# The order of SP's DMA issues in an attention, with the row scatters one at a time

**Trace summary.** How to read it: one execution, slowest core, us unless ns; L and a number is a source line. 1 busy time by engine, 2 the same in 40 slices (tenths; PEclk the granted TensorE clock), 3 DMA queues, 4 the chain that set the end, 5 groups by cost and what they waited for, 6 DMA issues and landing times.

```text
span 1654.5 us, 37493 instructions
## 1 busy us (share of the span) xinstructions
PE 1426.7 (86%) x13953; PEld 619.8 (37%) x13953; DVE 1228.3 (74%) x1862; ACT 1141.7 (69%) x2373; POOL 493.5 (30%) x850
## 2 busy tenths in 40 slices
PE   5679999999998888499888989998989899899940
PEld 2324444444434554022222223222322225889840
DVE  6788888888872565799888889998998884342434
ACT  7628888888886555189887877997878877434421
POOL 5413343333334564101000003100223332342455
PEclk9959999999999999599998999999999999999975
DMA  4612211212113443301223221112001311778941
GB/s 135 201 69 73 71 57 53 70 47 74 60 40 104 116 128 121 109 12 60 110 112 117 102 88 42 42 49 87 29 34 53 129 46 35 236 212 252 279 122 57
DMA packets 130548, 158.34 MB, mean 96 GB/s; under 512 B 17600, under 2 KB 103616, under 8 KB 130112
## 3 DMA queue, kind: packets, MB, share of 16 engines
q1 hardware_dynamic: 121152, 130.78, 25.2%
q0 software_dynamic: 9216, 25.18, 4.4%
HBM read 90.90 MB, written 68.96 MB: 97 GB/s over the span
## 4 chain that ended last, share of the span: by engine, by line
PE 40%; DVE 7%; DMA 6%; issue 5%; SPq 4%; POOL 3%; ACT 2%; POOLq 0%; ACTq 0%; DVEq 0%
PE bank L637 13%; PE banks L621 8%; PE banks L594 5%; DVE row_max L672 5%; PE banks L1529 5%; PE banks L1519 5%; DMA q_work<-max_T 2%; POOL probs L1338 2%; DMA qk_parts<-parts 1%; DMA reciprocals<-sums_rcp 1%; SPq L499 1%; SPq L529 1%; ACT o_sums L730 1%; DMA sorted_in<-v_all,slots 1%; PE banks L1510 1%
## 5 line engine op out<-in xcount | busy, mean ns | idle before, releaser
L672 DVE TENSOR_REDUCE row_max<-banks 128x2 f32<-128x1024 f32 (+3 forms) x896 | 940.6, 1105 | 116.9 <-PE banks L594 82.2
L716 ACT ACTIVATE probs<-banks 128x512 f32<-128x512 f32 (+3 forms) x1792 | 872.9, 553 | 178.3 <-PE banks L621 158.4
L637 PE MATMUL bank<-probs,v_ones 128*32 128x256 f32 (+3 forms) x7168 | 546.0, 377 | 9.6 <-ACT o_sums L730 7.8
L594 PE MATMUL banks<-k_work,q_work 48*128 48x512 bf16 (+3 forms) x1792 | 370.1, 379 | 55.2 <-DVE row_max L672 40.0
L621 PE MATMUL banks<-q_work,k_work 51*128 51x512 bf16 (+3 forms) x1792 | 385.7, 374 | 31.0 <-DMA q_work<-max_T 26.5
L621 PEld LDWEIGHTS banks<-q_work,k_work 51*128 51x128 bf16 x1792 | 107.1, 93 | 399.8 <-ACT probs L716 300.8
L637 PEld LDWEIGHTS bank<-probs,v_ones 128*32 128x32 f32 x7168 | 144.4, 109 | 285.0 <-ACT probs L716 167.4
L756 POOL DMA_DIRECT2D heads_out<-o_sums x64 | 36.5, 570 | 482.9 <-ACT o_sums L730 482.9
L2097 ACT ACTIVATE rope<-banks,expert 128x256 f32<-128x256 f32 x184 | 72.2, 475 | 113.1 <-PE banks L1519 98.8
L777 POOL TENSOR_SCALAR_AFFINE_SELECT probs<-probs 128x256 f32<-128x256 f32 x256 | 104.1, 411 | 124.7 <-ACT probs L716 124.1
L594 PEld LDWEIGHTS banks<-k_work,q_work 48*128 48x128 bf16 x1792 | 91.0, 96 | 95.8 <-DVE row_max L672 73.5
(11 more groups left out here) (195 smaller groups left out, 1062.4 us busy)
## 6 DMA issues: line engine op xcount, KB each, us to landing
expert<-expert_rows SPq DMA_DIRECT2D x46, 578.0 KB
qk_parts<-parts SPq DMA_DIRECT2D x64, 256.0 KB, 3.4
heads_out<-o_sums POOLq DMA_DIRECT2D x64, 256.0 KB, 3.8
sorted_in<-front SPq DMA_DIRECT2D x21, 512.0 KB, 6.1
q_work<-qk_parts SPq DMA_DIRECT2D x64, 128.0 KB
k_work<-qk_parts SPq DMA_DIRECT2D x64, 128.0 KB
parts<-sorted_in SPq DMA_DIRECT2D x46, 128.0 KB
q_work<-qk_parts SPq DMA_DIRECT2D x64, 64.0 KB
```

The costliest lines, as they stand in the source:

```text
L594: last = pe.matmul(to[:, par, 0:width], q[r:r + M0, pair, qt * P:(qt + 1) * P], k[r:r + M0, pair, kh * G:kh * G + width], start=True, stop ...
L637: last = pe.matmul(bank[7][32 * j:32 * j + 32, c0 + part * w:c0 + (part + 1) * w], v_ones[i % QB][:, kt, j, :], prob_slots[:, (e + j) % RI ...
L672: dve.tensor_reduce(self.row_max[:, qt * self.nh // NQT, :, pair, qt % (NQT // self.nh), kh], self.buf_of("chunk", g, c)[:, :, 0:width], A ...
L716: act.activation(prob_slots[:, e % RING, 0:width], self.ring_bank("exp", e)[:, 0:width], ACT.Exp, scale=SCALE).then_inc(s["exps"], 1)
```

**Starting point.**

| | us |
|---|---|
| median of 3 runs | 1666.42 |
| the profiled execution | 1656.38 |
| its span | 1654.5 |
| PE busy | 1426.7 (86%) |
| DVE busy | 1228.3 (74%) |
| ACT busy | 1141.7 (69%) |
| POOL busy | 493.5 (30%) |
| PE idle before the score matmuls of L621, most of it for the DMA q_work<-max_T | 31.0, of it 26.5 |

**Reference program.**

```python
# block 1
x = x + block1(layernorm(x))        # causal attention, gelu feed-forward
# block 2, on layernorm(x)
scores = einsum('bhqd,bhkd->bhqk', q, k) / sqrt(HD)
attn = softmax(scores, axis=-1)
x1 = layernorm(x + (attn @ v) @ Wo + bo) * g1 + be1
topk_p, topk_i = top_k(softmax(x1 @ Wg + bg), 2)
h = gelu(einsum('bsd,edf->bsef', x1, W1) + b1)
y = einsum('bsef,efd->bsed', h, W2) + b2
moe_out = einsum('bse,bsed->bsd', comb, y)
out = layernorm(x1 + moe_out) * g2 + be2
```

**Patch.** SP's loop over the groups has a new order: the maxima of a group's second half, then row loads, sums and reciprocals, then a first place for other DMAs, the maxima of the next group's first half, and a second place. The fills go three to a place from group 0 on (before, six to a group from group 1), the weight copies two to a place from group 6 on (before, three to a group from group 0). The fronts of the first two batches run in groups 6 and 10 and the sort in group 11. In the first stage of scatters, each waits until the one before has landed (before, the one before that); the blocks are cut anew and end in group 14. VectorE's reciprocals come after a third of the group's units.

```diff
-ON_WAY = (2, 2, 2)
+ON_WAY = (1, 2, 2)
-FRONT_GROUP = tuple(HG * q + 2 * HG - 1 for q in range(FIRST))
+FRONT_GROUP = tuple(HG * q + 2 * HG - (2 if q < JOINED else 1) for q in range(FIRST))
 SORT_GROUP = FRONT_GROUP[JOINED - 1] + 1
...
-            def sp(self, sp, between=None, before=None):
+            def sp(self, sp, between):
                 self.sp_maxima(sp, 0, 0)
-                for i in range(NG - 1):
-                    if before:
-                        before(i)
+                for i in range(NG):
                     for h in range(1, self.nh):
                         self.sp_maxima(sp, i, h)
-                    self.sp_maxima(sp, i + 1, 0)
-                    if i + QB < NG:
-                        sp.wait_ge(self.s["scores"], (i + 1) * self.ne)
-                        self.load(sp, i + QB)
-                    if between:
-                        between(i)
+                    if 0 < i <= NG - QB:
+                        sp.wait_ge(self.s["scores"], i * self.ne)
+                        self.load(sp, i - 1 + QB)
                     if i % HG == 0 and i:
                         self.load_sums(sp, i // HG - 1)
                     if i % HG == 1 and i > 1:
                         self.store_reciprocals(sp, i // HG - 1)
-                for h in range(1, self.nh):
-                    self.sp_maxima(sp, NG - 1, h)
+                    between(i, 0)
+                    if i + 1 < NG:
+                        self.sp_maxima(sp, i + 1, 0)
+                    between(i, 1)
...
-                        if what == "unit" and i % HG == 1 and i > 1 and n == self.nu * 2 // 3:
+                        if what == "unit" and i % HG == 1 and i > 1 and n == self.nu // 3:
                             self.reciprocals(dve, i // HG - 1)
...
-        SCATTER_AT = ((0, 1, 0, 2), (0, 2, 2, 4), (1, 0, 4, 7), (1, 1, 7, 9), (1, 2, 9, 11), (2, 0, 11, 14), (2, 1, 14, ST))
+        SCATTER_AT = ((0, 1, 0, 1), (0, 2, 1, 3), (1, 0, 3, 6), (1, 2, 6, 8), (2, 0, 8, 11), (2, 2, 11, 13), (3, 0, 13, ST))
...
-        FILLS = -(-len(fills) // (FRONT_GROUP[0] - 3))
-        LATE_RUN, MADE_RUN = -(-len(late) // (NG - 2)), -(-len(made) // (NG - 4))
+        FILLS = -(-len(fills) // (2 * (FRONT_GROUP[0] - 1)))
+        LATE_RUN, MADE_RUN = -(-len(late) // (NG - 2)), -(-len(made) // (2 * (NG - 2 - FRONT_GROUP[0])))
...
-            def load_ahead(i):
-                for q in range(FIRST):
-                    if i == FRONT_GROUP[q] - 1:
-                        for k in range(HALVES):
-                            load_front(q, k)
-                if i == NG - 2:
+            def load_beside(i, point):
+                if point == 0 and i + 1 in FRONT_GROUP:
+                    for k in range(HALVES):
+                        load_front(FRONT_GROUP.index(i + 1), k)
+                place = 2 * i + point
+                if place == 0:
+                    sp.wait_ge(set_up, 2)
+                for to in fills[FILLS * place:FILLS * (place + 1)]:
+                    sp.dma_start(to, fill[:, 0:to.shape[1], :]).then_inc(zeroed, 16)
+                place -= 2 * FRONT_GROUP[0]
+                for to, src in made[MADE_RUN * place:MADE_RUN * (place + 1)] if place >= 0 else ():
+                    sp.dma_start(to, src).then_inc(rows_made, 16)
+                if (i, point) == (NG - 2, 1):
                     sp.wait_ge(mid["x_out"], 16 * GROUPS)
                     sp.wait_ge(rows_made, 16 * len(made))
                     for m in range(W_BUFS):
                         load_expert(m)
-
-            def load_after(i):
-                for to, src in made[MADE_RUN * i:MADE_RUN * (i + 1)]:
-                    sp.dma_start(to, src).then_inc(rows_made, 16)
-                if i == 1:
-                    sp.wait_ge(set_up, 2)
-                for to in fills[FILLS * (i - 1):FILLS * i] if i else ():
-                    sp.dma_start(to, fill[:, 0:to.shape[1], :]).then_inc(zeroed, 16)
-                if i == NG - 2:
+                if (i, point) == (NG - 1, 0):
                     for m in range(X_BUFS - 1):
                         load_rows(m)
 
-            attend[2].sp(sp, between=load_after, before=load_ahead)
+            attend[2].sp(sp, load_beside)
```

More of the change, by code:

```diff
@@ L998, in _, with load_late @@
                         sp.dma_start(to, src).then_inc(loaded_masks, 16)
-            def load_late(i):
+            def load_late(i, point):
+                if point:
+                    return
                 for to, src in late[LATE_RUN * i:LATE_RUN * (i + 1)]:
                     sp.dma_start(to, src).then_inc(loaded_late, 16)
-            attend[1].sp(sp, between=load_late)
+            attend[1].sp(sp, load_late)
             def load_heads(n):
```

**Effect.** Change in run time: -1.6%.

The changed kernel takes 1639.08 us (median of 4 runs, 1631.17 to 1646.05) beside 1667.39 us of the kernel before (4 runs, 1662.81 to 1671.63): 28.3 us less, a ratio of 0.9837 with a 95% interval of 0.9807 to 0.9866. It is faster, by 1.6%.

The account below looks back on a forecast made before the run. The prediction took TensorE's waits for each half's maxima, late and queued behind fills, to bound the second attention. 35 us of stops won less 11 us for scatters gave 24 us, hence 1643 us, range 1627 to 1661.

Parts of the forecast that it names:

- the maxima queue behind the fills: Second attention, second half's maxima: their DMAs take 6.75 and 5.32 us straight behind the six 512 KB fills.
- the maxima also leave late: SP issues eight row loads, three weight copies and six fills ahead of the second half's maxima, so these leave late.
- the six stops: Second attention: six times in the trace TensorE stands waiting for a half's maxima, which makes 35 us.
- a stop costs 5.9 us: Second attention: 400 matmuls take 45 us at clock 0.92 with a stop, 39.1 us at the undisturbed rate.
- nearly all of the stops' time comes back: Second attention: maxima issued first and fills cut to three at a time win back nearly all of 35 us.
- fronts one group sooner move work without adding any: Fronts and sort run one group sooner; this moves work and adds none, so no time was counted for it.
- scatters one at a time cost about 11 us: Each scatter waits for the one before, losing 3 to 4 us a block, about 11 us in all.
- three blocks of four behind a store of heads: Scatter blocks on GpSimd where the loss falls, the maxima behind them: three such blocks now, two before.
- a scatter could take 6 us by itself: Rival: blocks of four take 24 us, three lose 45 us, time about 1677 us; slower by over 0.3% had chance 0.09.
- 35 less 11, 24 us: The forecast's sum: 35 us won from the six stops less about 11 us lost to scatters.

**Why the prediction was right in its sum and wrong in some steps.**

The main cause of the gain: before the change SP put six zero fills of 512 KB (five in the last case) into the DMA queues just ahead of the maxima that TensorE needs for the second half of a group, in four groups. These maxima landed 6.51 us after their last issue in the group looked at, and TensorE stood. Moving the fills alone behind the maxima, with nothing else of the change, made the kernel 23.7 us faster (1641.42 beside 1665.13 us); the whole change made it 28.3 us faster. Two costs stand against that: GpSimd's row scatters one at a time, which the change brought, and a wait of SP for stored reciprocals, which the kernel before had as well and the change only made smaller. A kernel with both taken out ran in 1622.98 us where the changed one took 1636.22 us, 13 us less.

- That the maxima queue behind the fills: right. TensorE's waiting for their DMAs in the second attention fell from 25.8 us to 11.1 us with the fills alone moved, and to 5.2 us with the whole change. But the maxima did not wait for all 16 DMA engines: these were fully busy from 832 to 839 us, while the fills ran (share 1.02), and at 0.13, two engines' worth, from 841 to 844.5 us, in most of which TensorE stood. With the fills behind the maxima, and so without the row loads just ahead, the share fell from 0.89 to 0.07 within two microseconds as they ended. Which DMAs kept the few engines back was not tested; the eight row loads ahead of the fills are the candidate.
- That the maxima also leave late: wrong for four of the six stops. ScalarE's copy ended at 836.27 us and SP issued at 836.30 us, and in the other three SP came 0.03 to 0.28 us after the copy; its time on 17 issues ahead of them cost next to nothing. In the other two stops SP was late, by 6.0 us (copy ended at 968.79 us, issued at 974.79 us) and 6.3 us, but not for fills: it waited for the reciprocals' store to land before it loaded what a front (output projection, layernorm and gate of a batch) needs. The prediction took six stops for one kind, caused by fills, and there were two kinds.
- That a stop costs 5.9 us, more than the wait, as the clock falls: right, a little low. By the beat of the halves (from one copy of output sums to the next, 18.85 us undisturbed) the six lost 5.3 to 7.8 us, 39.7 us in all, where the prediction had 35. Windows of the kernel before show the second part of the price, first the wait, then the stretch after it (engines as PE, PEld, DVE, ACT, POOL, then the clock):

```profile
840.00:846.00 6.00, 2.06 (x24) 0.56 (x24) 2.57 (x3) 2.10 (x4) 0.00 (x0) 0.82 0.12 47
846.00:851.40 5.40, 5.40 (x38) 0.94 (x36) 3.09 (x3) 2.80 (x6) 0.00 (x0) 0.56 0.00 0
```

  In the 5.4 us after the wait the granted share is 0.56, nearly the lower level of 1.2 GHz throughout, and TensorE does 38 matmuls; the changed kernel, in the same stretch of its own span, does 58 at 1.00.
- That nearly all of the stops' time comes back: four of six went. The two in which SP waits for the reciprocals stayed, a half earlier, and lost 1.3 and 6.6 us where they had lost 7.4 and 7.8. So 31.8 of 39.7 us came back.
- That fronts one group sooner move work without adding any: they added none, but they are why two stops stayed. The loads of a front still come straight behind the store of the reciprocals that they need. SP waits there 8.3 and 7.9 us for it to land (7.7 and 6.2 us before), with the next maxima behind it. With SP's new order and the fronts in their old groups there was no such wait. Loading the fronts after those maxima took the lost half of 6.6 us away, and the kernel ran at 0.978 of the one before, where the changed one ran at 0.9837 and 0.9806. So the earlier group itself costs nothing; the loads' place in SP's order does.
- That scatters one at a time cost about 11 us: right in kind, and nearly in size. TensorE waited 18.0 us for maxima held up on GpSimd, where it had been 5.3 us before, and not at all with two under way again. In time that was worth about 6 us (1632.64 for 1639.08 us), and 9 us by the ratios. The place was mostly right: the prediction named three blocks of four behind a store of heads, and these made 12.5 of the 18.0 us. Two blocks of six ahead of a store made 4.9 us; one of them alone took 20.4 us.
- That a scatter could take 6 us by itself, the way to a slower kernel: it did not. Most landed in 2.2 to 2.5 us; the slow ones took 3.0 to 5.9 us.

So 35 less 11, 24 us, stood beside a measured 28. The stops cost 39.7 us and not 35, 7.9 us of that stayed, and the scatters took 6 to 9 us and not 11. The errors partly cancel, and that is luck; the sum alone would not have shown it.

The maxima landed later with more ahead of them in SP's queue: in the changed kernel, with only a front's loads ahead, the four DMAs of one set landed 2.62 us after the last issue; behind 3 MB of fills it was 6.51 us. The Trainium skill, "DMA: Bandwidth & Descriptors", section "Queues, rings and completion order", says that each DMA engine takes the descriptors of a queue in ring order; the later landing behind the fills agrees with that.

SP's new order with the fronts and the scatters as before gained 47 us by the medians (1618.16 beside 1665.13 us) where its trace shows 35 us in the second attention. The two traced executions lie only 31 us apart: that of the kernel before (1656.38 us) was 8.8 us under its median, the other (1625.17 us) 7.0 us above. Why executions of one kernel spread so far stays open.

**What to carry to other kernels.**

When a small transfer on the critical path shares a queue with bulk transfers that nobody waits for, issue the bulk straight behind it, not ahead of it; here one such move of the same bytes was worth 1.4%. Compare the end of the producer with the issue, and the issue with the landing: that tells a late issuer from a full queue, and the two need different cures. For a full queue look at the DMA share during the wait: here 0.13 showed that only a few engines were still behind. Before you place a load earlier, look at what it waits for, and at who stands behind it on the same queue: a wait for a store that was issued a moment ago holds up everything after it.

**What the runs showed of the hardware that was not expected.**

- A store of reciprocals, one DMA of 64 KB issued right behind eight row loads, landed only 8.40 and 8.82 us after the start of its issue in the changed kernel. The DMA share from 1076 to 1082.5 us, in the second of these waits, was 0.27. A small store is not quick when what lies ahead of it in its queue is not.
- A scatter issued by GpSimd landed in 2.27 us by itself and in 5.0 to 5.9 us while SP's row loads and weight copies were under way: SP issued eight row loads from 1254.29 us on, and the scatters of 1256.06 and 1261.49 us took 5.17 and 5.92 us. The Trainium skill, "DMA: Bandwidth & Descriptors", section "Queues, rings and completion order", says that each DMA engine goes round the queues that have work, packet by packet; slower scatters beside another queue's bulk agree with that.
- The executions of one kernel spread over up to 17 us (1660.51 to 1677.36 us for the kernel before; 1631.17 to 1646.05 us for the changed one), while the stops in two traces of the changed kernel fell on the same halves and were within 0.1 us of each other (1.3 us, and 6.6 and 6.7 us). A difference of 8 us needs the trace beside the median.
